# Neural values and weight quantisation placed elsewhere, and a last sequence in two halves

## The diff under test

The matmul, gelu and small matmuls of the neural values leave the stage of the projections and run inside levels 0 and 1 of the first pair, 2 and 3 of the second; the importance alone stays ahead of the gates. Scaling and rounding of the gate and up weights move on VectorE from levels 0 and 1 to the stage of the inputs, and the scaling back from level 2 to level 0. In the tail the last sequence's MLP goes ahead of feed-forward 6's down products, and its norms, MLP, feed-forward norm, quantisation, last sum and store go by halves of 256 tokens.

```diff
+HALVES = 2
+HC = NT // HALVES
+HS = S // HALVES
+LAST = B - 1
+LAST_F = NFFN - 1
...
-                v.wait_ge(e["nu_psum"], i * NQ + q + 1)
-                bk = nu_bank(i, q)
-                step(v.tensor_scalar(of(ug[:, i], q), bk[:, NT * DS:NT * DS + NT], w["irb2"], 0.0, ALU.add, ALU.is_gt))
-                v.tensor_tensor(of(nu[:, i], q), bk[:, 0:NT * DS].rearrange("p (c k) -> p c k", k=DS), spread(w["nmb2"], 1, NT), ALU.add)
+                v.wait_ge(e["imp_psum"], i * NQ + q + 1)
+                step(v.tensor_scalar(of(ug[:, i], q), side_bank(q)[:, 0:NT], w["irb2"], 0.0, ALU.add, ALU.is_gt))
                 v.tensor_tensor(of(kqk, q)[:, :, 2, :], of(kqk, q)[:, :, 0, :], spread(of(ug[:, i], q), 2, DS), ALU.mult)\
                     .then_inc(e["gates_ready"], 1)
+            def neural_values(i, q):
+                v.wait_ge(e["nu_psum"], i * NQ + q + 1)
+                v.tensor_tensor(of(nu[:, i], q), side_bank(q)[:, 0:NT * DS].rearrange("p (c k) -> p c k", k=DS), spread(w["nmb2"], 1, NT), ALU.add)\
+                    .then_inc(e["nu_ready"], 1)
...
+            def last_attended(h):
+                v.wait_ge(e["wo_done"], NS)
+                v.tensor_tensor(last_xb(h), last_xb(h), in_chunks(bank(5)[:, h * HS:(h + 1) * HS]), ALU.add).then_inc(e["att_ready"], 1)
+                v.wait_ge(e["att_ready"], LAST + h + 1)
+                statistics("mlp", LAST + h, last_xb(h))
+            def last_mlp_input(h):
+                v.wait_ge(e["gyT_psum"], LAST)
+                normalise("mlp", LAST + h, last_xb(h), Yg[:, h * HC:(h + 1) * HC], w["g2"], w["be2"]).then_inc(e["gy_ready"], 1)
+            def last_residuals(h):
+                v.wait_ge(e["gy_ready"], LAST + h + 1)
+                step(v.tensor_tensor(last_xb(h), last_xb(h), spread(w["mb2"], 1, HC), ALU.add))
+                step(v.tensor_tensor(half_of(X, LAST, h), last_xb(h), half_of(X, LAST, h), ALU.add))
...
+            def last_add_mlp(h):
+                v.wait_ge(e["m2_psum"], LAST + h + 1)
+                v.tensor_tensor(half_of(X, LAST, h), half_of(X, LAST, h), in_chunks(bank(h)[:, 0:HS]), ALU.add).then_inc(e["x3_ready"], 1)
+                v.wait_ge(e["x3_ready"], LAST + h + 1)
+                statistics("ffn", LAST_F + h, half_of(X, LAST, h))
+            def last_ffn_input(h):
+                v.wait_ge(e["fyT_psum"], LAST_F)
+                v.wait_ge(e["hq_ready"], NG * LAST_F)
+                y = Yf[:, h * HC:(h + 1) * HC]
...
+            v.wait_ge(s_gu, 32)
+            scaled_down(chain0, v, gu_nat, flat_fm[0:88, 0:8 * P], 88)
             lengths(0, 0)
             lengths(0, 1)
             path_scores(0)
             gates(0, 0)
             gates(0, 1)
+            rounded(chain0, v, flat_fm[0:88, 0:8 * P], flat_sg[0:88, 0:8 * P], flat_fb[0:88, 0:8 * P])
...
+                    if k == NEURAL[i][1]:
+                        for q in range(NQ):
+                            neural_values(i, q)
                     if i == 0:
                         if k == 0:
-                            v.wait_ge(s_gu, 32)
-                            scaled_down(chain0, v, gu_nat, flat_fm[0:88, 0:8 * P], 88)
-                        if k == 1:
-                            rounded(chain0, v, flat_fm[0:88, 0:8 * P], flat_sg[0:88, 0:8 * P], flat_fb[0:88, 0:8 * P])
-                        if k == 2:
                             scaled_up(chain0, v, flat_fm[0:88, 0:8 * P], flat_sg[0:88, 0:8 * P], flat_fb[0:88, 0:8 * P], gu_nat, 88)\
...
             scales(6, 0)
+            for h in range(HALVES):
+                last_attended(h)
             scales(6, 1)
-            attended(B - 1)
+            for h in range(HALVES):
+                last_mlp_input(h)
+            for h in range(HALVES):
+                last_residuals(h)
             to_grid(6, 0)
-            mlp_input(B - 1)
             to_grid(6, 1)
-            both_residuals(B - 1)
+            for h in range(HALVES):
+                last_add_mlp(h)
+            for h in range(HALVES):
+                last_ffn_input(h)
             down_sum(6)
-            add_mlp(B - 1)
-            ffn_norm(7)
-            ffn_scaled_down(7)
-            ffn_exponents(7)
-            ffn_rounded(7)
             scales(7, 0)
             scales(7, 1)
             to_grid(7, 0)
             to_grid(7, 1)
-            down_sum(7)
+            for h in range(HALVES):
+                last_down(h)
...
             scaled(6, 0)
+            for h in range(HALVES):
+                norm_of("mlp", LAST + h, HC)
             scaled(6, 1)
-            norm_of("mlp", B - 1)
             rescaled(6, 0)
             rescaled(6, 1)
-            norm_of("ffn", 7)
+            for h in range(HALVES):
+                norm_of("ffn", LAST_F + h, HC)
...
+                        if k == NEURAL[i][0] and n in (1, 4):
+                            neural_hidden(i, n // 4)
+                        if i == 0 and (k, n) == (1, 0):
+                            path_weights(0)
...
-            def hidden(i, q):
+            def importance_hidden(i, q):
 
                 if i:
                     t.wait_ge(e["kqv_ready"], i * NQ + NQ)
-                    if q:
-                        t.wait_ge(e["gelu_ready"], i * NQ + q)
-                t.matmul(nm_bank(i, q), w_nm[:], YTa[:, q], start=True, stop=True).then_inc(e["nm_psum"], 1)
                 t.matmul(ir_bank(i, q)[0:DS, :], w["irw1"], YTa[:, q], start=True, stop=True).then_inc(e["ir_psum"], 1)
 
-            def neural_values(i, q):
-                t.wait_ge(e["gelu_ready"], (i + 1) * NQ if i else q + 1)
-                t.wait_ge(e["kqv_ready"], i * NQ + q + 1)
-                bk = nu_bank(i, q)
+            def importance(i, q):
+                t.wait_ge(e["gi_ready"], i * NQ + q + 1)
                 for c in range(NT):
                     n = q * NT + c
-                    t.matmul(bk[:, c * DS:(c + 1) * DS], gn[:, n * P:(n + 1) * P], w["nmw2"], start=True, stop=True)
-                    ins = t.matmul(bk[:, NT * DS + c:NT * DS + c + 1], gi[:, n * P:(n + 1) * P], w["irw2"], start=True, stop=True)
+                    ins = t.matmul(side_bank(q)[:, c:c + 1], gi[:, n * P:(n + 1) * P], w["irw2"], start=True, stop=True)
+                ins.then_inc(e["imp_psum"], 1)
+            def neural_hidden(i, q):
+                if i:
+                    t.wait_ge(e["x1_ready"], NQ)
+                t.matmul(side_bank(q), w_nm[:], YTa[:, q], start=True, stop=True).then_inc(e["nm_psum"], 1)
+            def neural_values(i, q):
+                t.wait_ge(e["gn_ready"], i * NQ + q + 1)
+                for c in range(NT):
+                    n = q * NT + c
+                    ins = t.matmul(side_bank(q)[:, c * DS:(c + 1) * DS], gn[i][:, n * P:(n + 1) * P], w["nmw2"], start=True, stop=True)
                 ins.then_inc(e["nu_psum"], 1)
...
+                    t.wait_ge(e["fyT_ready"], f + c // HC + 1)
+                    t.wait_ge(e["g_ready"], (LAST + HALVES) * NJ)
+                    if c >= 2:
+                        t.wait_ge(e["gu_ready"], f * NT + c - 1)
...
+            def last_mlp_hidden(h, j):
+                i = h * NJ + j
+                t.wait_ge(e["gyT_ready"], LAST + h + 1)
+                if i >= 3:
+                    t.wait_ge(e["g_ready"], LAST * NJ + i - 2)
+                t.matmul(m1_half_bank(h, j), w["w1"][:, j * P:(j + 1) * P], YTg[:, h * HS:(h + 1) * HS], start=True, stop=True)\
+                    .then_inc(e["m1_psum"], 1)
...
+                t.wait_ge(e["fy_ready"], LAST_F + h + 1)
+                t.wait_ge(e["att_ready"], LAST + HALVES)
+                t.wait_ge(e["hqT_ready"], LAST_F * NT)
...
-            hidden(0, 0)
-            hidden(0, 1)
-            neural_values(0, 0)
-            neural_values(0, 1)
+            for q in range(NQ):
+                importance_hidden(0, q)
+            for q in range(NQ):
+                importance(0, q)
...
+                        if k == NEURAL[i][0] and n in (3, 6):
+                            if i == 0:
+                                t.wait_ge(s_nm, 2)
+                            neural_hidden(i, n // 6)
+                        if k == NEURAL[i][1] and n in (3, 6):
+                            neural_values(i, n // 6)
...
-                        else:
-                            hidden(1, c - 2)
+                        if c == 2:
+                            for q in range(NQ):
+                                importance_hidden(1, q)
+                        if c == 3:
+                            for q in range(NQ):
+                                importance(1, q)
...
-                if i == 0:
-                    neural_values(1, 0)
-                    neural_values(1, 1)
...
             out_project(NS - 1)
+            last_mlp_yT(0)
+            for j in range(NJ):
+                last_mlp_hidden(0, j)
+            last_mlp_yT(1)
+            last_mlp_out(0)
+            for j in range(NJ):
+                last_mlp_hidden(1, j)
```

(124 more changed lines are left out.)

76 lines of the change are left out of this document (40 added, 36 removed).

## The computation

```python
k, q = l2norm(x @ Wk.T), l2norm(x @ Wq.T); v = x @ Wv.T
imp = sigmoid(gelu(x @ ir_w1.T + ir_b1) @ ir_w2.T + ir_b2)      # importance
nu  = gelu(v @ nm_w1.T + nm_b1) @ nm_w2.T + nm_b2               # neural values
# scan over tokens; fH, sH are 64x64 states, ns a 64-vector:
fH += .2 * (k v' - k (k' fH) - fH); u_slow = imp > .5
sH = .99 * sH + .01 * u_slow * (k v' - k (k' sH))
ns += (surprise > .7) * (nu - ns) * .1
o = p0 * q' fH + p1 * q' sH + p2 * ns
# x += rms(o) @ Wo.T
# x += ffn(ln(x)): fp4(silu(fp4(y) @ fp4(Wg).T) * (fp4(y) @ fp4(Wu).T)) @ fp4(Wd).T
# x += linear attention(ln(x)); x += gelu(ln(x) @ w1 + b1) @ w2 + b2
# x += ffn(ln(x))
```

## The kernel as it stood

| what | busy or time, us |
|---|---|
| TensorE matmuls, whole span | 628.5 (84%) |
| VectorE, whole span | 518.0 (69%) |
| ScalarE, GpSimd | 294.7 (39%), 233.7 (31%) |
| granted TensorE clock, mean | 0.905 |
| one small matmul of the neural values (L1391), of the importance (L1392), on the chain | 0.36 to 0.62, 0.31 to 0.51 |
| rounding of the gate and up weights on VectorE (L345, L346, L349), first levels | 0.61, 0.84, 1.96 |
| scaling of the same weights (L332, L334, L338) | 1.13, 0.56, 1.23 |
| feed-forward 6, one chunk on TensorE: transposes (L1478), down product (L1485) | 0.92, 1.65 |
| last MLP on TensorE: transposes, hidden (L1595), out (L1601) | 0.87, 6.41, 3.85 |
| TensorE in 702 to 706 us; in 706 to 716 us | 3.74 of 4.00; 0.49 of 10.00 |

### Its profile

The page is one execution under the profiler, slowest core; times in us unless marked ns, Lnnn a source line. Parts: engine busy times, 40 slices in busy tenths (PEclk is TensorE's granted clock), DMA queues, the critical chain, the costliest instruction groups (busy, mean ns, idle before and its releaser), DMA issues.

```text
span 746.1 us, 12050 instructions
## 1 busy us (share of the span) xinstructions
PE 628.5 (84%) x4231; PEld 512.3 (69%) x4231; DVE 518.0 (69%) x1353; ACT 294.7 (39%) x608; POOL 233.7 (31%) x286
## 2 busy tenths in 40 slices
PE   3998789887778666999999999999999989983744
PEld 2777768666766564778887777887878758873423
DVE  4369865666866884898679669776895795648145
ACT  1503333322343215344644465447444644440221
POOL 1166720534563204331142132203220422123022
PEclk9869989867999789999999999999999999995775
DMA  5400000000000000000000000000000000000000
GB/s 149 174 0 2 1 1 1 1 0 1 1 1 2 0 1 1 1 2 1 1 1 1 3 1 1 1 1 1 1 2 16 1 0 2 15 1 0 15 0 14
DMA packets 7393, 7.81 MB, mean 10 GB/s; under 512 B 1190, under 2 KB 6822, under 8 KB 7206
## 3 DMA queue, kind: packets, MB, share of 16 engines
q1 hardware_dynamic: 7334, 7.04, 3.0%
HBM read 5.47 MB, written 1.57 MB: 9 GB/s over the span
## 4 chain that ended last, share of the span: by engine, by line
PE 55%; DVE 32%; issue 7%; ACT 4%; POOL 2%; DMA 0%; POOLq 0%; DVEq 0%; SPq 0%; ACTq 0%
PE PS L1464 5%; PE PS L1569 4%; PE PS L1418 3%; DVE LBD L463 3%; PE PS L1541 3%; PE PS L1511 2%; PE PS L1512 2%; PE PS L1485 2%; PE PS L1567 2%; PE PS L1518 2%; DVE fb L349 2%; PE PS L1550 2%; PE PS L1580 2%; PE PS L1595 2%; DVE bst L389 2%
## 5 line engine op out<-in xcount | busy, mean ns | idle before, releaser
L973 POOL TENSOR_TENSOR LBD<-LBD 128x130 f32<-128x130 f32 x32 | 16.7, 522 | 193.9 <-DVE LBD L664 193.9
L1569 PE MATMUL PS<-kT,R 128*128 128x65 f32 x512 | 72.2, 263 | 2.5 <-POOL LBD L975 2.1
L1569 PEld LDWEIGHTS PS<-kT,R 128*128 128x128 f32 x512 | 67.8, 191 | 8.3 <-issue 7.2
L657 DVE TENSOR_TENSOR R<-PS,w_a 128x512 f32<-128x512 f32 x64 | 41.1, 684 | 41.2 <-PE PS L1541 41.2
L636 DVE SCALAR_TENSOR_TENSOR LAT<-PS,LXc 128x512 f32<-128x512 f32 x64 | 41.2, 685 | 33.7 <-ACT LXc L1157 33.6
L1089 ACT COPY LTb<-PS 128x256 f32<-128x256 f32 x80 | 28.5, 374 | 82.2 <-PE PS L1403 82.0
L1150 ACT ACTIVATE LXc<-PS 128x512 f32<-128x512 f32 x64 | 38.2, 597 | 51.5 <-PE PS L1511 42.3
L1418 PE MATMUL PS<-LXc,LTb 128*128 128x128 f32 (+1 forms) x384 | 56.2, 291 | 0.0
L1418 PEld LDWEIGHTS PS<-LXc,LTb 128*128 128x128 f32 x384 | 53.0, 210 | 2.3 <-issue 1.0
L897 POOL TENSOR_TENSOR nrstd<-nvar,mhalf 128x4 f32<-128x4 f32 x24 | 24.6, 1027 | 81.1 <-DVE nvar L396 80.6
L915 POOL TENSOR_TENSOR LXc<-LBD 128x128 f32<-128x128 f32 x80 | 37.9, 480 | 34.4 <-DVE LBD L463 31.6
(11 more groups left out here) (252 smaller groups left out, 1564.9 us busy)
## 6 DMA issues: line engine op xcount, KB each, us to landing
w_b<-pack_b SPq DMA_DIRECT2D x1, 3011.0 KB, 12.6
X<-x SPq DMA_DIRECT2D x4, 256.0 KB, 3.7
y<-X SPq DMA_DIRECT2D x4, 256.0 KB, 2.3
w_a<-pack_a SPq DMA_DIRECT2D x1, 322.5 KB, 4.6
zscr<-pows SPq DMA_DIRECT2D x1, 256.0 KB, 2.0
zscr<-YTf SPq DMA_DIRECT2D x1, 256.0 KB, 2.7
decay_t<-zscr SPq DMA_DIRECT2D x4, 64.0 KB, 2.1
su<-gate SPq DMA_DIRECT2D x1, 176.0 KB
```

The costliest lines, as they stand in the source:

```text
L657: v.tensor_tensor(SC[:, p % 2, :, h, :], sc, spread(tri, 1, NT), ALU.mult).then_inc(e["sc_ready"], 1)
L1569: ins = t.matmul(to[:, h * DV:(h + 1) * DV], SC[:, p % 2, c, h, :], VV[:, p % 2, c, h, :], start=(c == 0), stop=True, skip_group_check=True)
```

## Expected

Bound by turns: TensorE and its chain between projections and key transposes, VectorE in the first levels, one serial chain over all engines in the tail. 5 + 5 + 3 - 1 + 13 = 25 us, from 746.9 to 722, range 712 to 732.

## Timing with the edit

The whole change takes 730.23 us, the median of four runs (728.77 to 731.04), against 746.43 us before (745.04 to 749.04). That is 16.2 us, and the quotient of the two medians is 0.978. Ratios leave out executions well above a kernel's fastest: of 13 of the kernel before, five at 756.46 to 852.49 us, and two of four of the kernel with the weight quantisation put back. The profiled execution has a span of 728.6 us.

What follows compares the result with a forecast made beforehand.

Steps and rivals of the forecast that it cites:

- 12 us from the front: Work ahead of the attention: 5 us off each pair's front, 3 gained in pair 0's levels, 1 lost in pair 1's.
- 13 us from the tail: Tail: 12 us gained by last transposes near 703 instead of 715.51, and 1 more by the halved end.
- The tail's mechanism: Tail: the last MLP goes first, down products fill the wait for norm and quantisation, and the halves overlap; 13 us gained.
- the moment at which the MLP's input is ready: Tail: the last MLP's input is ready on VectorE at 682.4, but TensorE took it at 693.20 before the change.
- The down products were counted with 9.5 us: Tail: TensorE's work from about 681 was put at 0.9 + 6.4 + 4 to 7 (by clock) + 9.5 us.
- Front, ahead of the key transposes: 5 us for each pair: Neural hidden matmul to key transposes, 11.04 and 10.56 us of TensorE work: 5 us off each as matmuls leave.
- Levels: 3 us gained in the first pair, 1 us lost in the second: Inverse's levels: about 4 us TensorE and 0.8 us VectorE return per pair; near 7 us VectorE work leaves pair 0.
- The forecast's strongest way to a slower kernel, 751 us: Whole kernel: VectorE waits, moved work meets half clock and the tail gains nothing, giving 751 us; slower had chance 0.03.
- VectorE's wait for the weights ahead of the lengths: Stage of the inputs: VectorE waits for the gate and up weights before the lengths; part of the 751 us case.
- Work moved onto a TensorE at half clock: Levels: all that is moved into them lands on a TensorE at half clock; part of the 751 us case.
- the tail, whose queues might have delivered in the wrong order: Tail: POOL and ACT queues deliver in the wrong order and nothing is gained there; part of the 751 us case.

## Afterwards

### Why the prediction was right in its time and wrong in its parts

The change made the kernel 16.2 us faster (730.23 us, ratio 0.9742), where 722 us with a range of 712 to 732 was forecast. The time lies inside the range, at its upper end. The sum was made of 12 us from the front and 13 us from the tail. The front brought nothing that shows and the tail 19.1 us, so that the time came out in the range partly by luck: one term was far too large and the other too small.

**The main cause is the tail**, above all its order: the last sequence's MLP is done before feed-forward 6's down products instead of behind them. The runs show it: with the tail's edits alone the kernel took 0.9713 of the time before (0.9663 to 0.9764), with the front's edits alone 1.0017 (0.9964 to 1.0069). From the attention's last mask to feed-forward 7's first gate and up matmul it is 53.9 us before and 35.3 us after; the traces of all kernels with the new tail in halves show 35.2 or 35.3 us, the two with the old one 53.8 and 53.9.

*The tail's mechanism was right, its size was too small.* The prediction said that the last MLP is taken up when its input is ready, and that the down products fill the wait for norm and quantisation: 13 us, 1 of them from the halved end. From the last mask to the end of the kernel the traces show 82.7 us before and 63.6 us after, 19.1 us less. The idle part was right: TensorE waited 9.9 us for feed-forward 6's hidden and 9.8 us for feed-forward 7's input before, and 7.6 us once after, 12.1 us less. Two terms were mis-sized.

The first is the moment at which the MLP's input is ready. It was left where it was before, 19.0 us behind the last mask, and came 15.3 us behind it, because VectorE now takes the norm ahead of the rounding of feed-forward 6's hidden; in the kernel with the last sequence in one part it came after 15.6 us, so this is the order and not the halves.

The second is TensorE's clock. The down products were counted with 9.5 us, a figure that no row shows: from feed-forward 6's first transposes to the end of its last down product they took 12.8 us at 1.2 GHz before and 7.7 us at 2.4 GHz after. Over the whole stretch the mean granted clock rose from 0.68 to 0.85, and TensorE was busy 6.3 us less (27.9 to 21.7 us). What differs is what stands behind the first long wait. Before, the down products with their small waits came first, and TensorE stayed at 1.2 GHz for 19.8 us; with the MLP first it was at 2.4 GHz after 4.4 us, and after 7.4 us with the last sequence in one part. Whether the MLP's denser work does it, or the first wait being shorter (7.6 and 7.9 instead of 9.2 us), no run separates. The Trainium skill, TensorE: Matmul & The Clock Gate, section "What's actually happening", says that "the default state is throttled, and activity releases the throttle"; these rows agree, with 1.2 GHz behind each long wait and 2.4 GHz after some work.

The order does most of it: with the MLP first but the last sequence in one part the stretch from the last mask to feed-forward 7's gate and up matmuls was 39.6 us at 0.83, so that the order is worth 14.3 and the halves 4.3 us.

*Front, ahead of the key transposes: 5 us for each pair.* The prediction took that off because half of TensorE's work between projections and key transposes leaves. Right in kind, and a little small: 7.1 and 5.7 us came off (32.0 to 24.9, 29.5 to 23.8 us), and with the neural values alone put back both came back (31.7 and 29.4 us).

*Levels: 3 us gained in the first pair, 1 us lost in the second.* This step failed. The prediction took VectorE as the limit of the first pair's levels, since in eight of their microseconds it was busy 7.90 of 8.00, and let the neural values' work run in TensorE's free time. Over the whole of the levels VectorE was busy 38.5 and TensorE 38.2 of 45.1 us, so neither was the limit alone. With the neural values moved and the quantisation left in the levels, TensorE was busy 4.4 us more and the levels took 50.7 us instead of 45.1. With the quantisation moved out, they took 42.0 us without the neural values and 44.9 us with them: no gain where 3 us were forecast. In the second pair, where nothing leaves, they grew by 3.3 us (57.3 to 60.6), not 1. In none of these three comparisons did TensorE's idle time in the levels shrink by more than 0.2 us, so the moved work filled next to none of it. The likely reason is that the two engines hand tiles to one another there and the new pieces stand in that chain; no run shows it by itself.

*What the prediction left out: VectorE beside GpSimd.* Freed from the neural values, the second pair's gates now run just when GpSimd does four large products. Three gate operations took 1.76, 2.39 and 2.19 us instead of 0.42, 0.68 and 0.42, and the key transposes waited for them. With the products held back until the gates were done they took 0.42, 0.68 and 0.42 us, and the two stretches around the transposes were 4.0 us shorter together, with the same busy time of TensorE. In the whole kernel that gain is not clear of the noise (0.9666, 0.9589 to 0.9744, against 0.9742). Before the change two of them had been long too (2.07 and 1.75 us), but beside TensorE's neural values, and the key transposes ran without a wait.

*And the clock in front.* From the end of the first pair's levels to the second pair's norm transposes the work is the same in all kernels. It took 26.4 to 27.1 us in five traces (clock 0.87 before the change) and 30.2 to 30.6 us in three (clock 0.72 with the whole change). The whole change is among the long ones, by 3.7 us. Whether the change brings this about is open: all three long ones have the whole front, but with the whole front and the last sequence in one part the stretch took 27.1 us. The same holds for the 3.3 us between the second pair's levels and the attention, where even the kernel with the old front and the new tail took 73.5 us, and the one before 67.6.

So the front's account, up to the end of the second pair's levels, is 12.8 us gained, 4.4 us lost between the key transposes and the first levels (1.0 and 3.4), 3.1 us in the levels and 3.7 us of clock: 1.6 us gained net in the trace of the whole change, and nothing that the times show.

The forecast's strongest way to a slower kernel, 751 us, named three things. VectorE's wait for the weights ahead of the lengths did not show: the first pair's key transposes came 7.1 us sooner. Work moved onto a TensorE at half clock did not either: the first pair's levels, where it went, ran at a granted clock of 0.91, against 0.89 before. And the tail, whose queues might have delivered in the wrong order, gained 19.1 us.

### What to carry to other kernels

Cut the two traces where the same instruction starts, before any sum is believed: a total that comes out right may be one part that did nothing and one that did more. In a serial tail look for work that is ready early and let it fill the waits of what is late; here it paid twice, 12.3 us of idle time and 6.3 us by the clock at which TensorE did the rest. Work moved into a stretch where two engines are about equally busy can cost its whole length, even where the engine that takes it has idle time on the page: here 2.9 to 5.6 us. Read the limit from the whole stretch and not from its busiest part. And work that comes free earlier must be looked at beside what GpSimd does at that moment.

### What the runs showed of the hardware

Most of the spread between executions of one kernel goes with TensorE's clock. In 13 executions of the kernel before, the mean granted clock was 0.907 at 745.02 us, 0.899 at 750.18, 0.892 at 752.57, 0.876 at 764.62 and 0.706 at 852.49. In the stretch from the second pair's levels to the attention, with the same work in each, the lengths are 67.6, 70.9, 73.6 and 76.8 us at 0.85, 0.78, 0.76 and 0.70, and TensorE's busy time is 48.2, 52.2, 54.2 and 58.1 us. One execution of the kernel with the weight quantisation put back took 1501.01 us at 1.00, which the clock does not explain.

VectorE operations with two operands in SBUF were long beside GpSimd's products, and ended as if they had waited for them: the three gate operations ended at 141.34, 143.65 and 146.14 us, and the products beside them at 141.06, 143.11 and 145.86, each 0.3 to 0.5 us sooner. That is about what the operations take alone (0.42, 0.68 and 0.42 us). The products were longer too, 2.19, 2.09 and 2.67 us instead of 1.91, 1.91 and 2.34 with the gates done first. The Trainium skill, SBUF — State Buffer, section "Who interferes with whom", says that a VectorE instruction with two SBUF inputs contends with a GpSimd instruction that reads SBUF, since its second input comes through the shared read interface; these rows agree, with 2.39 us beside GpSimd and 0.68 us alone.
